# Attention block on eight images: one of GpSimd's seven additions of softmax probabilities is done by VectorE in images 1 to 6

### What is the reference?

```python
def ref(x, gamma, beta, wq, bq, wk, bk, wv, bv, wp, bp):   # x: (8, 32, 32, 64) float32
    xn = group_norm(x, gamma, beta)                        # 8 groups, over H, W and the group's channels
    xf = xn.reshape(B, N, C)                               # N = 1024 pixels, C = 64
    q = xf @ wq + bq
    k = xf @ wk + bk
    v = xf @ wv + bv
    attn = jnp.einsum('bnc,bmc->bnm', q, k) * scale        # scale = C ** -0.5
    attn = jax.nn.softmax(attn, axis=-1)
    out = jnp.einsum('bnm,bmc->bnc', attn, v)
    out = out @ wp + bp
    return (xf + out).reshape(B, H, W, C)
```

### What does the change do?

In images 1 to 6 the addition of the fifth probability tile (`i == 4`, `MIDDLE`) leaves GpSimd's list and stands in VectorE's, between the maxima of chunks 4 and 5 of the next image. It waits for the exponential of tile 4 and for GpSimd's third addition; GpSimd's next addition (`i == 5`) waits for it by a semaphore of its own. Image 0 keeps its seven additions on GpSimd and image 7 its seven on VectorE. The other edits adapt the counts of `sum_done`.

```diff
--- before.py
+++ after.py
@@ -24,6 +24,7 @@
     EPS = 1e-5
     RING = 3
     SUMS = T - 1
+    MIDDLE = 4
     DMA = 16
     COLUMNS = 5
     CONSTS = 2 * P + COLUMNS
@@ -179,6 +180,7 @@
         pv_done = sem("pv_done")
         attn_copied = sem("attn_copied")
         sum_done = sem("sum_done")
+        middle_sum_done = sem("middle_sum_done")
         last_sum_done = sem("last_sum_done")
         den_made = sem("den_made")
         den_turned = sem("den_turned")
@@ -196,6 +198,11 @@
 
         def exists(b):
             return b < BATCH
+
+        def sums_done(b, i):
+            if b == 0:
+                return i
+            return SUMS + (SUMS - 1) * (b - 1) + (i if i < MIDDLE else i - 1)
 
         def key_block(i):
             return PAIRS - 1 - i // 2
@@ -285,7 +292,10 @@
                         pool.wait_ge(den_made, b - 1)
                     so_far = probs[0]
                 else:
-                    pool.wait_ge(sum_done, SUMS * b + i - 1)
+                    if b > 0 and i == MIDDLE + 1:
+                        pool.wait_ge(middle_sum_done, b)
+                    else:
+                        pool.wait_ge(sum_done, sums_done(b, i - 1))
                     so_far = prob_sum[b % 2]
                 nc.gpsimd.tensor_tensor(prob_sum[b % 2][:, :], so_far[:, :], probs[i][:, :],
                                         ALU.add).then_inc(sum_done, 1)
@@ -317,7 +327,8 @@
             for b in range(LAST):
                 s, z = b + 2, b + 3
                 for i in range(1, T):
-                    sum_probs(b, i)
+                    if b == 0 or i != MIDDLE:
+                        sum_probs(b, i)
                     if b == 0 and i == 3:
                         rstd_of(2)
                     if b == 0 and i == 4:
@@ -407,7 +418,10 @@
                 act.wait_ge(scores_made, T * b + i + 1)
                 if b > 0:
                     act.wait_ge(pv_done, T * (b - 1) + i + 1)
-                    act.wait_ge(sum_done, SUMS * (b - 1) + max(i, 1))
+                    if b > 1 and i == MIDDLE:
+                        act.wait_ge(middle_sum_done, b - 1)
+                    else:
+                        act.wait_ge(sum_done, sums_done(b - 1, max(i, 1)))
                 nc.scalar.activation(probs[i][:, :], scores[flip_of(b, i)][:, :], ACT.Exp,
                                      scale=SCALE).then_inc(exp_done, 1)
 
@@ -573,6 +587,12 @@
                     dve.wait_ge(y_stored[b % 2], DMA * (b // 2))
                 nc.vector.tensor_tensor(y_out[b % 2][:, :], misc[:, :], residual[b][:, :],
                                         ALU.add).then_inc(y_done, 1)
+
+            def sum_middle(b):
+                dve.wait_ge(exp_done, T * b + MIDDLE + 1)
+                dve.wait_ge(sum_done, sums_done(b, MIDDLE - 1))
+                nc.vector.tensor_tensor(prob_sum[b % 2][:, :], prob_sum[b % 2][:, :], probs[MIDDLE][:, :],
+                                        ALU.add).then_inc(middle_sum_done, 1)
 
             def sum_last(b, i):
                 dve.wait_ge(exp_done, T * b + i + 1)
@@ -646,6 +666,8 @@
                 reduce_chunk(p, 4, wide)
                 if b == 0:
                     add_eps(2, misc[:, VAR_COL])
+                if b > 0:
+                    sum_middle(b)
                 reduce_chunk(p, 5, wide)
                 if b == 0:
                     later_steps(s)
@@ -917,7 +939,7 @@
                     pe.wait_ge(sum_T_done, z)
                     group_mean(z, misc[:, SECOND_MEAN_COL if b == 0 else MEAN_COL])
                 if b > 0:
-                    pe.wait_ge(sum_done, SUMS * b)
+                    pe.wait_ge(sum_done, sums_done(b - 1, T - 1))
                     denominators(b - 1, prob_sum[(b - 1) % 2], misc)
                 next_max_chunk(p, 3)
                 next_tile(b, 4)
```

### Where does the old version spend its time?

The page is one execution under the profiler, slowest core; times in us unless marked ns, Lnnn a source line. Parts: engine busy times, 40 slices in busy tenths (PEclk is TensorE's granted clock), DMA queues, the critical chain, the costliest instruction groups (busy, mean ns, idle before and its releaser), DMA issues.

```text
span 192.9 us, 3133 instructions
## 1 busy us (share of the span) xinstructions
PE 183.8 (95%) x1172; PEld 99.0 (51%) x1172; DVE 128.8 (67%) x191; ACT 114.3 (59%) x180; POOL 142.8 (74%) x85
## 2 busy tenths in 40 slices
PE   7999997989999999999999999999999999989992
PEld 7857763544444464445544464446443645434432
DVE  3327367669766697659866787579666957619873
ACT  3567019668767578666948494857466554336601
POOL 4157145999979997999899979998999979970000
PEclk9755599999999999999999999999999999999999
DMA  4540000000000001000100010000100010001002
GB/s 140 192 186 3 0 0 0 0 2 2 5 0 0 3 2 54 2 3 2 54 3 0 1 57 3 0 0 5 55 0 0 2 58 0 2 2 58 0 12 97
DMA packets 3262, 4.84 MB, mean 25 GB/s; under 512 B 704, under 2 KB 1328, under 8 KB 3248
## 3 DMA queue, kind: packets, MB, share of 16 engines
q1 hardware_dynamic: 3248, 4.65, 6.7%
HBM read 2.49 MB, written 2.10 MB: 24 GB/s over the span
## 4 chain that ended last, share of the span: by engine, by line
PE 77%; DVE 11%; POOL 4%; ACT 3%; issue 2%; DMA 1%; SPq 0%; DVEq 0%; ACTq 0%; POOLq 0%
PE attn L793 26%; PE scores L738 19%; PE wide L716 10%; PE scores L816 7%; DVE chunk_max L539 7%; PE scores L703 4%; POOL prob_sum L290 4%; PE misc L810 3%; PE misc L801 2%; PE scores L709 2%; PE scores L716 1%; ACT q_hi L358 1%; DVE den_T L551 1%; ACT probs L411 1%; DMA max_rows<-max_T 1%
## 5 line engine op out<-in xcount | busy, mean ns | idle before, releaser
L290 POOL TENSOR_TENSOR prob_sum<-prob_sum,probs 128x1024 f32<-128x1024 f32 x42 | 101.3, 2411 | 5.4 <-POOL prob_sum L290 0.5
L539 DVE TENSOR_REDUCE chunk_max<-wide 128x1 fp32r<-128x1024 f32 x60 | 73.1, 1218 | 33.5 <-PE wide L716 33.0
L411 ACT ACTIVATE probs<-scores 128x1024 f32<-128x1024 f32 x64 | 62.8, 1022 | 28.5 <-PE scores L738 28.0
L793 PE MATMUL attn<-probs,values 128*64 128x512 f32 x256 | 62.0, 605 | 0.0
L716 PE MATMUL wide<-k_hi,q_hi 64*128 64x512 f32 x120 | 29.3, 484 | 2.3 <-DVE chunk_max L539 1.5
L793 PEld LDWEIGHTS attn<-probs,values 128*64 128x64 f32 x256 | 15.5, 136 | 26.1 <-issue 21.9
L738 PE MATMUL scores<-q_hi,key_hi 64*128 64x512 f32 x128 | 27.3, 421 | 1.1 <-ACT probs L411 0.6
L738 PE MATMUL scores<-q_lo,key_hi 64*128 64x512 f32 x128 | 25.5, 392 | 0.0
L738 PE MATMUL scores<-q_hi,key_lo 64*128 64x512 f32 x128 | 25.3, 389 | 0.0
L716 PEld LDWEIGHTS wide<-k_hi,q_hi 64*128 64x128 f32 x120 | 11.6, 188 | 24.7 <-DVE chunk_max L539 18.4
L290 POOL TENSOR_TENSOR prob_sum<-probs 128x1024 f32<-128x1024 f32 x7 | 16.7, 2384 | 7.7 <-ACT probs L411 7.7
(11 more groups left out here) (117 smaller groups left out, 179.8 us busy)
## 6 DMA issues: line engine op xcount, KB each, us to landing
x_T<-in_x_turned_dram SPq DMA_DIRECT2D x8, 256.0 KB, 6.7
out_dram<-y_out SPq DMA_DIRECT2D x7, 256.0 KB, 2.0
out_dram<-y_out SPq DMA_DIRECT2D x2, 128.0 KB, 1.7
max_rows<-max_T SPq DMA_DIRECT2D x14, 4.0 KB
packed<-in_packed_dram SPq DMA_DIRECT2D x1, 192.0 KB, 3.9
packed<-in_packed_dram SPq DMA_DIRECT2D x1, 130.5 KB, 2.5
bp_all<-in_bp_dram SPq DMA_DIRECT2D x1, 32.0 KB, 4.8
beta_all<-in_beta_dram SPq DMA_DIRECT2D x1, 32.0 KB, 6.4
```

Of the source, the lines that this page charges most:

```text
L290: nc.gpsimd.tensor_tensor(prob_sum[b % 2][:, :], so_far[:, :], probs[i][:, :], ALU.add).then_inc(sum_done, 1)
L411: nc.scalar.activation(probs[i][:, :], scores[flip_of(b, i)][:, :], ACT.Exp, scale=SCALE).then_inc(exp_done, 1)
L539: nc.vector.reduce_max(chunk_max[:, p, j:j + 1], made_in[:, :], AX.X).then_inc(max_done, 1)
L793: product = nc.tensor.matmul(attn[x_half * C:(x_half + 1) * C, :], values[b][:, t * C:(t + 1) * C], probs[i][:, x_half * HALF:(x_half + 1) ...
```

### What were the times without the change?

| | before |
|---|---|
| time, median of 3 runs | 188.18 us (188.14 to 188.74) |
| span of the profiled execution | 192.9 us |
| PE busy | 183.8 us (95%) |
| POOL busy | 142.8 us (74%) |
| DVE busy | 128.8 us (67%) |
| ACT busy | 114.3 us (59%) |
| the 49 additions on POOL | 101.3 us (42) and 16.7 us (7) |
| the 60 chunk maxima on DVE | 73.1 us busy, 33.5 us idle before them |

### What was expected?

The prediction took TensorE to set the pace in images 1 to 6, with GpSimd off the path. Five images by 0.45 us and one by 0.8 us add 3.05 us, nothing saved: 191.2 us, range 189.6 to 192.2 us.

### Did it help?

Change in run time: +1.3%.

| | before | after |
|---|---|---|
| time, median of 4 runs | 188.38 us (188.14 to 188.74) | 191.44 us (190.67 to 198.30) |
| ratio after / before | | 1.0126, 95% interval 1.0081 to 1.0170 |
| span of the profiled execution | 192.9 us | 189.4 us |
| granted clock in its first 30 us | 0.72 | 1.00 |
| from the first transpose of image 1's maxima to that of image 7's | 120.90 us | 123.87 us |

What follows compares the result with a forecast made beforehand.

Steps and rivals of the forecast that it cites:

- the 2.38 us taken from GpSimd buy nothing: Images 1 to 6: GpSimd does not set the pace, so removing its 2.38 us addition saves nothing; freed time becomes waiting.
- GpSimd's third addition gates the new one on VectorE: Before chunk 5's maximum: VectorE's addition cannot use the whole 1.07 us gap, since GpSimd's third addition must be done.
- The sum, 0.45 us in each of five images and 0.8 in the sixth, 3.05 us: Chunk 5's maximum in images 1 to 6: five delays of 0.45 us and one of 0.8 us, 3.05 us more.
- The end of GpSimd's third addition in image 3: GpSimd in image 3: from a pitch of about 2.57 us, the third addition ends near 102.0, perhaps 102.15 us.
- the exponential of tile 4 ends at 101.98 us: Image 3, the other input VectorE's addition waits for: tile 4's exponential was read as ending at 101.98 us.
- TensorE's fill of chunk 6 waited 0.36 us for chunk 5's maximum: TensorE before the change: its fill of chunk 6 was said to wait 0.36 us for chunk 5's maximum.
- all of it passes on to TensorE and nothing gives it back: After chunk 5's maximum: its whole delay, 0.3 to 0.5 us in image 3, reaches TensorE; nothing later in the image recovers it.
- The comparison of VectorE's 1.07 us of idle time with an addition of 1.22 us: VectorE before chunk 5's maximum: a 1.22 us addition is put where image 3 had 1.07 us idle.
- The way to the other side: GpSimd's third additions half a microsecond sooner, exponential early enough: addition fits the gap, about 188.4 us; chance within 0.3% 0.09.

### Why was the prediction right?

The main cause of the measured outcome (188.38 to 191.44 us, ratio 1.0126, interval 1.0081 to 1.0170) is that VectorE, in front of chunk 5's maximum, waits for GpSimd's third addition. It holds that maximum 0.42 to 0.54 us in images 1 to 5 and 0.76 us in image 6, 3.00 us in all, and TensorE's fill of chunk 6 waits for that maximum. With any instruction of 1.22 us standing there behind that wait, and GpSimd's own work left as it was, the kernel took 191.86 us (an addition) and 191.95 us (a maximum over one tile); with the latter and no such wait it took 188.95 us.

Point by point:

- That the 2.38 us taken from GpSimd buy nothing: right. With GpSimd's fifth-tile addition left out in six images and nobody making it, the kernel took 188.37 us against 188.55 for the kernel before measured with it, ratio 1.0000 (0.9969 to 1.0031). GpSimd's busy time fell from 142.8 to 128.4 us in the changed kernel, and it idled 9.2 us for VectorE.
- That GpSimd's third addition gates the new one on VectorE: right. In the changed kernel the idle time before VectorE's addition is 0.35 us in image 3, ended by GpSimd.
- The sum, 0.45 us in each of five images and 0.8 in the sixth, 3.05 us: the trace after has 0.43, 0.42, 0.42, 0.43, 0.54 and 0.76, 3.00 us. The end of GpSimd's third addition in image 3, put at 102.0 to 102.15 us from a merged row, stands in the trace at 99.80 + 2.37 = 102.17 us.
- That the exponential of tile 4 ends at 101.98 us, nearly as late as the third addition: wrong. That row is the exponential of tile 5. Tile 4's, the first row below, ended at 100.37 us, 1.8 us before the third addition. The sum did not rest on it, as the addition was the later one either way.
- That TensorE's fill of chunk 6 waited 0.36 us for chunk 5's maximum before the change: misread. Those 0.36 us are idle time of the weight load; the fill's matmuls, the second row below, had no idle time before them, and in the changed kernel they have 0.36 us. What was concluded, that there is no slack, held: the last products before this fill start at 103.94 us, 0.33 us ahead of it, where such products start 0.23 us apart, so by this estimate TensorE was already held by about 0.1 us.

```profile
99.34 1.03 ACT L411 ACTIVATE probs<-scores 128x1024 f32<-128x1024 f32 x1 [2.47 <-PE scores L738]
...
104.27 0.51 PE L716 MATMUL wide<-k_hi,q_hi 64*128 64x512 f32 x2
```

- That all of it passes on to TensorE and nothing gives it back: right for this place. The stretch from image 0's to image 6's transposes of maxima grew by 2.97 us. It is a matter of place, not of the work: with the addition one chunk further down VectorE's list the kernel took 188.54 us, since the 0.45 us by which it held chunk 6's maximum were gone at chunk 7's.
- The comparison of VectorE's 1.07 us of idle time with an addition of 1.22 us was misleading. Instructions on VectorE start 1.14 us apart though each is recorded at 1.22, so a maximum over one tile in this place, waiting for no addition of GpSimd, fits in images 1 to 5 (distance 2.29 to 2.30 us, as before) and costs 0.45 us in image 6 alone.
- The way to the other side, that with a third addition done sooner the time would stay within noise, at about 188.4 us: no run made that addition sooner. The estimate from the one-tile maximum is 0.49 us of loss even then, as image 6 had no room for it.

What the prediction did not have at all is that the two engines collide. An addition of two other tiles on VectorE in that place, with no wait for GpSimd, and with GpSimd at work beside it, was drawn out to 1.30 to 1.75 us, and the stretch grew by 1.85 us where the one-tile maximum cost 0.49. I had expected 188.4 to 188.9 us for that kernel; it took 191.18. In the changed kernel this collision does not arise, because the wait puts VectorE's addition behind GpSimd's third, and GpSimd's next waits for VectorE.

So of the changed kernel's 2.97 us, 0.49 is the price of any VectorE instruction in this place (image 6), and the rest, about 2.5 us, that of the wait for the third addition; both are differences of these kernels' stretches. Dropping the wait for an addition with two inputs, if the sum allowed it, would regain no more than about 3.31 - 1.85 = 1.46 us while GpSimd goes on adding. The two kernels that kept all of GpSimd's additions and had the wait lost 0.3 us more than the changed one in image 2 (distances 3.06 and 3.04 us), because GpSimd's third addition starts 0.3 us later there, after a pause of 0.48 us where the other images have 0.14; the kernel before has this pause too. What stays open is why GpSimd pauses there.

### What carries over to other kernels?

Before giving an engine an instruction from another engine's chain, look for the last of its inputs to be ready, and compare that time with the start of whatever stands behind it: the busy shares (67% for VectorE here) said there was room, and the room was 0.4 us too early. One place further down the list the same move was free, because its inputs were long done and the other engine had 0.45 us of slack there; but it gained nothing either, as the relieved engine was not on the path. When an instruction seems not to fit an idle gap, compare starts with starts and not durations with gaps.

### What did the runs show of the hardware?

- VectorE and GpSimd held each other up. An addition on VectorE with both inputs in SBUF, started while GpSimd's addition ran, ended 1.08 to 1.09 us after GpSimd's had ended in all six images, whether its start was recorded 0.34 us (image 3) or 0.67 us (image 2) before that end, and GpSimd's next addition took 3.17 to 3.18 us in place of 2.38 (3.39 to 3.42 us where VectorE's addition started just ahead of it, behind the wait). A maximum over one SBUF tile in the same place took 1.21 us each time, and GpSimd's additions beside it 2.36 to 2.40. The Trainium skill says under "SBUF — State Buffer", section "Who interferes with whom", that a VectorE instruction with two SBUF inputs contends with a GpSimd instruction that reads SBUF, that the lock is exclusive, and that the order of issue decides which of the two waits; the trace agrees, with the numbers just given. The same rule bears on a small row: GpSimd's second addition, beside VectorE's 0.55 us subtraction of two SBUF inputs (L525 before the change), took 2.61 to 2.63 us in images 1 to 5, in the kernel before as well, and 2.38 in image 6, where nothing of the kind ran beside it. That addition stands in the chain that VectorE waited for, so by an estimate from these rows about 0.25 of the 0.42 us per image come from it; no run took it away.
- Back-to-back VectorE instructions of 128 x 1024 f32 start 1.14 us apart while each is recorded at 1.21 to 1.23 us.
